# An encoder block on one core: convolution and statistics a batch ahead, and the third bf16 part on GpSimd

## Chip, cores and metric

The kernel runs on one core of a Trainium2 chip. The metric is the device time of one execution in microseconds. A core has a matrix engine (PE), whose results lie in PSUM; VectorE (DVE), ScalarE (ACT) and GpSimd (POOL) for the rest; and SyncE (SP), which here issues nearly all DMAs. Each engine works through its own instructions in their written order and waits on semaphores.

## What is computed

For 32 batches of 256 x 128 values: a convolution of five taps, a normalised causal attention of 8 heads, and a mixture of 8 experts of which each token takes one.

```python
h = tok(x, W, b)                       # windows of 5 rows, 252 rows left, einsum 'btd,du->btu'
h = h + attn(layernorm(h), ...)        # own layernorm, gamma, beta; 8 heads of 16; causal softmax; w_out
h = h + ffn(layernorm(h), ...)         # softmax router, argmax expert: relu(x W1 + b1) W2 + b2, times its probability
```

All is float32. Scores come from bf16 matmuls, for which q and k are each written as a sum of three bf16 parts.

## The kernel before

The first stage is a pipeline over the 32 batches, one batch a step, each engine with its own `step(i)`. In step `i` an engine works on several batches at once: batch `i` is convolved, normalised and projected, `j = i-1` is split into parts, `n = i-2` has its scores and row maxima, `s = i-3` its maxima transposed, `b = i-4` its exponentials, `u = i-5` its output projection, `r` and `q` the router. Steps run over the heads `hd` 0 to 7, and the code of a step says after which head each piece of work is issued. A second stage gathers the tokens of each expert in tiles of 128.

The pieces that matter here, by name and line:

- PE `conv` (L1017): ten matmuls for batch `i`, five after the scores of head 0 and five after head 1. `x_transpose` (L1008) of the batch to come after head 3, `z3_transpose` (L1139) after head 4, `project_qk` (L1036) after head 6. `scores` (L1059 to L1063) of head 0 waits for the six stacks of its batch (`stack_in`).
- DVE `tokens`, `token_stats`, `token_moments` (L783 to L796): h and its moments. `normalise` (L803) makes z. `row_max` (L745) reads the scores. `first_rest` (L778) is q, k minus their first part, `third_parts` (L771) the rest minus the second part. `residual_moments` (L835, L836) closes on the maxima of head 7 in DVE's order.
- ACT copies out of PSUM: `xT_copy` (L576), `nmaxT_copy` (L612), and the exponentials (L570). The first and second parts are casts there (L595, L599).
- POOL `keep_causal` (L478), one select a head, needs that head's exponential. `norm_factors` (L488 to L496) waits for the moments of batch `i`, `norm_factor2` (L512 to L517) for those of `residual_moments`, `add_bias` is L503, `scatter` (L528) two indirect DMAs.
- SP, in each step in this order: x of a coming batch; the splits of batch `j` to DRAM, first, second and third part, each after a wait for its part (L380); the maxima of batch `s` into Q (L387); the six stacks of batch `j` from DRAM into Q and K (L400), of which the fifth also waits for the third split to land. No later one overtakes an earlier one:

```python
for n, part, out_sem in ((0, part1, split_out), (1, part2, split_out), (2, part3, third_out)):
    wait(sp, part, b)
    sp.dma_start(splits[d, 2 - n:4 + n:1 + 2 * n].rearrange("s p t -> p s t"), split(d, n)).then_inc(out_sem[d], 16)
```

The functions that the change touches:

Of the kernel before, what the change touches and what calls it, by code (L numbers as in the profile page):

```python
# [22 lines left out]
ALU = mybir.AluOpType  # L23
# [9 lines left out]
def build(nc, x, tok_w, tok_b, w_qkv, w_out, b_out, gamma, beta, w_r, b_r, w_1, b_1, w_2, b_2, out):  # L33
# [28 lines left out]
    with ExitStack() as ctx:  # L62
# [370 lines left out]
        def _(pool):  # L433
            g = nc.gpsimd
# [72 lines left out]
            def norm_factor2(b):  # L507
# [8 lines left out]
                wait(pool, pool_rstd2, b)  # L516
                g.tensor_tensor(neg_mz2[0:HALF, c], neg_m2[0:HALF], rstd2[0:HALF, c], ALU.mult).then_inc(rstd2_sb, 1)  # L517

            def scatter(b, n):

                c = b.r % 4
                if n == 0:
                    wait(pool, slot_sb, b)
                    wait(pool, gate_sb, b)
                    wait(pool, id_sb, b)
                    wait(pool, z3_sb, b, per=2)
                    wait_apart(pool)
                g.indirect_dma_start(bins, bass.IndirectOffsetOnAxis(ap=slot[0:HALF, c, n:n + 1], axis=0),  # L528
                                     rec[0:HALF, c, n, :], None, bounds_check=E * BIN - 1,
                                     oob_is_err=False).then_inc(scattered[b.r % 4], 16)  # L530

            def step(i):
                b, u, q = i.lag(4), i.lag(5), i.lag(7)
                for hd in range(HEADS):
                    if hd == 2 and i.live():
                        norm_factors(i)
                    if b.live():
                        keep_causal(b, hd)
                    if hd == 3 and q.live():
                        scatter(q, 0)  # L540
                    if hd == 5 and q.live():
                        scatter(q, 1)
                    if hd == 7:
                        if u.live():
                            norm_factor2(u)
                        if i.live():
                            add_bias(i)
# [15 lines left out]
        def _(act):  # L563
# [91 lines left out]
            def step(i):  # L655
                s, b, u, r = i.lag(3), i.lag(4), i.lag(5), i.lag(6)
                for hd in range(HEADS):
                    if hd == 2:
                        if u.live():
                            oT_copy(u)  # L660
                        if s.live():
                            nmaxT_copy(s)
                    if hd == 3 and i.lag(1).live():
                        v_copy(i.lag(1))
                    if hd == 4 and i.lag(-1).live():
                        xT_copy(i.lag(-1))
                    if hd == 5 and r.live():
                        z3T_copy(r)
                    if hd == 6 and u.live():
                        cT_copy(u)  # L670
                    if hd == 7 and i.live():
                        qk_copy(i)
                    if b.live():
                        exp_scores(b, hd)
                    if hd == 0 and i.lag(1).live():
                        second_parts(i.lag(1))
                    if hd == 3 and r.live():
                        normalise2(r)
                    if hd == 6 and i.live():
                        zT_copy(i)  # L680
                        residual(i)
                    if hd == 7 and r.live():
                        logit_exp(r)
# [21 lines left out]
        def _(dve):  # L705
# [56 lines left out]
            def max_part2(b):  # L762
# [1 line left out]
                wait(dve, nmp2, b)  # L764
                v.tensor_tensor(nmax[0:HALF, c, 0:2, 2, :], nmax[0:HALF, c, 0:2, 1, :], upper(nmax[0:HALF, c, 0:2, 1, :]),
                                ALU.subtract).then_inc(nmp3, 1)

            def third_parts(b):
                wait(dve, part2, b)
                wait_dma(dve, third_out, b.lag(2))  # L770
                v.tensor_tensor(split(b.r % 2, 2), rest[:, b.r % 2], split(b.r % 2, 1),  # L771
                                ALU.subtract).then_inc(part3, 1)

            def first_rest(b):
                c = b.r % 2
# [128 lines left out]

            def step(i):

                j, n, u, r, q = i.lag(1), i.lag(2), i.lag(5), i.lag(6), i.lag(7)

                def turn(*work):
                    for stage, b, *rest_of in work:  # L910
                        if b.live():
                            stage(b, *rest_of)

                turn((row_max, n, 0), (third_parts, j), (exp_sum, q), (record_gate, q))
                turn((row_max, n, 1))
                turn((tokens, i), (row_max, n, 2), (positions, q), (token_stats, i), (own_position, q), (token_moments, i))
                if isinstance(i.k, int) and i.n == 0:
                    fold_biases()
                turn((slot_sum, q), (row_max, n, 3), (slot_number, q))
                turn((prob_sums, u), (divide, u), (row_max, n, 4))  # L920
                if isinstance(i.k, int) and i.n < 2:

                    v.memset(K[ROWS:MROWS, 2 * i.n:2 * i.n + 2], 1.0).then_inc(s_fill, 1)
                turn((row_max, n, 5), (normalise, i, 0), (normalise, i, 1), (record_id, r))
                turn((row_max, n, 6), (logit_bias, r), (logit_max, r))
                turn((residual, u), (logit_diff, r), (row_max, n, 7), (hits, r), (residual_stats, u), (first_hit, r),
                     (second_max, n), (residual_moments, u), (one_expert, r), (max_part1, n), (first_rest, i), (max_part2, n))

            pipeline(dve, step)


# [54 lines left out]
        def _(pe):  # L986
# [15 lines left out]
            def x_transpose(b):  # L1002
                wait_dma(pe, x_in, b)

                wait(pe, v_sb, b.lag(2))
                wait(pe, h2_sb, b.lag(7))
                for n in range(2):
                    last = tp(ps[:, M0, n * 128:(n + 1) * 128], xt[:, b.r % 4, n, :], ident[:])  # L1008
                last.then_inc(xT_ps, 1)

            def conv(b, n):
                if n == 0:
                    wait(pe, xT_sb, b)

                    wait(pe, zT_sb, b.lag(1))
                for k in range(TAPS):
                    last = mm(ps[0:HALF, M1, n * D:(n + 1) * D], xT[:, b.r % 2, n * HALF + k:(n + 1) * HALF + k],  # L1017
                              tok_w_sb[:, k, :], start=(k == 0), stop=(k == TAPS - 1))
                if n == 1:
                    last.then_inc(conv_ps, 1)  # L1020

            def z_transpose(b):
                wait(pe, z_sb, b, per=2)

                wait(pe, h_sb, b)
                for n in range(2):
                    last = tp(ps[:, M1, n * HALF:(n + 1) * HALF], z[0:HALF, b.r % 2, n, :], ident[0:HALF, 0:HALF])
                last.then_inc(zT_ps, 1)
# [9 lines left out]

            def project_v(b):

                wait(pe, h2_sb, b.lag(5))
                wait(pe, xT_sb, b.lag(-1))
                for n in range(2):
                    last = mm(ps[0:HALF, M0, n * D:(n + 1) * D], zT[:, b.r % 2, n * HALF:(n + 1) * HALF], w_v[:],
                              start=True, stop=True)
                last.then_inc(v_ps, 1)
# [69 lines left out]
            def c_transpose(b):  # L1116
                wait(pe, cn_sb, b)

                wait(pe, xT_sb, b.lag(-6))
                wait(pe, z3T_sb, b.lag(1))  # L1120
                for n in range(2):
                    last = tp(ps[:, M0, n * HALF:(n + 1) * HALF], cn[0:HALF, b.r % 2, n, :], ident[0:HALF, 0:HALF])
                last.then_inc(cT_ps, 1)
# [8 lines left out]
            def z3_transpose(b):  # L1132
                wait(pe, z3_sb, b, per=2)

                wait(pe, xT_sb, b.lag(-7))
                wait(pe, v_sb, b.lag(-5))
                wait(pe, h2_sb, b)
                for n in range(2):
# [29 lines left out]
            pe.wait_ge(s_ident, 1)  # L1168
            x_transpose(Row(0, 0))
            pe.wait_ge(tokeniser_in, 32)  # L1170

            def step(i):
                j, n, s, b, u, r, q = i.lag(1), i.lag(2), i.lag(3), i.lag(4), i.lag(5), i.lag(6), i.lag(7)
                for hd in range(HEADS):
# [7 lines left out]
                        logits(r)  # L1182
                    if n.live():
                        scores(n, hd)
                    if hd < 2 and i.live():
                        conv(i, hd)
                    if hd == 1:
                        if isinstance(i.k, int) and i.n == 0:
                            fold_biases()
                        if u.live():  # L1190
                            values(u, 1)
                    if hd == 2 and j.live():
                        project_v(j)
                    if hd == 3:
                        if u.live():
                            heads_transpose(u)
                        if i.lag(-1).live():
                            x_transpose(i.lag(-1))
                    if hd == 4 and r.live():
                        z3_transpose(r)  # L1200
                    if hd == 5 and u.live():
                        c_transpose(u)
                    if hd == 6:
# [61 lines left out]
```

## Time and profile before

| | us |
|---|---|
| median of 3 runs | 585.27 |
| lowest, highest | 580.66, 586.75 |
| profiled execution (its span) | 581.36 (579.6) |

| engine | busy us | share of the span |
|---|---|---|
| PE (its weight loads) | 476.1 (397.6) | 82% (69%) |
| DVE | 419.8 | 72% |
| POOL | 382.1 | 66% |
| ACT | 346.7 | 60% |

The profile is of one execution. Busy shares are means over the start, the even part of the pipeline, its end and the expert stage; what limits one stage is read in that stage. The chain of work is followed back from the last instruction to whatever released each one. Matmuls overlap, so a matmul's own duration is longer than the distance to the next.

### The profile page before, as it was taken

The numbers are of one execution on the slowest core, as the hardware profiler recorded it, in microseconds if no ns is written. First come the engines' busy times: TensorE is split into PE (matmuls) and PEld (weight loads), VectorE is DVE, ScalarE is ACT, GpSimd is POOL, SyncE is SP. The second block draws the span as 40 slices with busy tenths as digits, with TensorE's granted clock in tenths as the row PEclk, the third lists the DMA queues.
The fourth block names the chain that finished last, engine by engine and source line by source line (L and its number), as shares of the span: only waits on it lengthen the run. The fifth ranks groups of instructions, "written<-read, shape, count | busy, mean of one in ns | idle before, by whom it ended". The sixth has DMA issues, their size and how long they took to land.

```text
span 579.6 us, 17485 instructions
## 1 busy us (share of the span) xinstructions
PE 476.1 (82%) x4393; PEld 397.6 (69%) x4393; DVE 419.8 (72%) x1588; ACT 346.7 (60%) x910; POOL 382.1 (66%) x766
## 2 busy tenths in 40 slices
PE   5468899999999999999999999999978518686750
PEld 4456778888788888888887888887655317566640
DVE  3555677888888888888888888888875446666650
ACT  1223667777776777777677777777757206554520
POOL 4112355677778778777867777776868415777774
PEclk9677899999999999999999999999999658977875
DMA  3134354354444434444433444433421146555520
GB/s 82 37 112 121 101 147 137 110 169 127 142 128 121 118 109 133 130 132 126 120 114 118 134 131 125 122 117 100 127 67 36 40 129 178 160 148 159 149 84 15
DMA packets 67456, 67.44 MB, mean 116 GB/s; under 512 B 35139, under 2 KB 58447, under 8 KB 67410
## 3 DMA queue, kind: packets, MB, share of 16 engines
q1 hardware_dynamic: 60498, 53.92, 32.6%
q0 software_dynamic: 6336, 12.47, 6.8%
q10 hardware_dynamic: 576, 0.53, 0.3%
q8 instruction: 19, 0.31, 0.3%
q14 instruction: 27, 0.22, 0.1%
HBM read 40.46 MB, written 26.48 MB: 115 GB/s over the span
## 4 chain that ended last, share of the span: by engine, by line
PE 56%; issue 11%; DVE 8%; DMA 8%; ACT 7%; POOL 3%; SPq 2%; DVEq 2%; POOLq 0%; ACTq 0%
PE ps L1017 13%; PE ps L1036 6%; PE ps L1088 6%; PE ps L1075 4%; DMA out_dram<-y,tile_in 4%; PE ps L1061 3%; PE ps L1063 3%; ACT rec L642 3%; PE ps L1059 2%; PE ps L1091 2%; PE ps L1139 2%; DVEq L304 2%; DMA K<-splits 2%; PE ps L1128 2%; PE ps L1149 2%
## 5 line engine op out<-in xcount | busy, mean ns | idle before, releaser
L745 DVE TENSOR_REDUCE nmax<-ps 126x3 f32<-126x378 f32 x256 | 139.3, 546 | 54.8 <-PE ps L1063 51.8
L570 ACT ACTIVATE P<-ps 126x378 f32<-126x378 f32 x256 | 123.3, 485 | 8.8 <-PE ps L1077 8.6
L478 POOL TENSOR_SCALAR_AFFINE_SELECT P<-P 126x252 f32<-126x252 f32 x256 | 102.8, 424 | 17.3 <-ACT P L570 15.4
L555 POOL DMA_INDIRECT out_dram<-y,tile_in x70 | 70.0, 999 | 35.1 <-DVE y L980 19.6
L1017 PE MATMUL ps<-tok_w_sb,xT 128*126 128x128 f32 x640 | 86.6, 286 | 1.6 <-DMA tok_b_sb<-in_L_tok_b_dram 1.6
L528 POOL DMA_INDIRECT bins<-rec,slot x64 | 67.2, 1051 | 24.9 <-issue 15.8
L1017 PEld LDWEIGHTS ps<-tok_w_sb,xT 128*126 128x126 f32 x640 | 81.7, 202 | 2.2 <-DMA tok_b_sb<-in_L_tok_b_dram 2.0
L1075 PE MATMUL ps<-Q,K 99*126 99x252 bf16 x256 | 73.1, 287 | 0.1
L1063 PE MATMUL ps<-causal,ident_bf 126*126 126x252 bf16 x256 | 70.6, 276 | 0.0
L1061 PE MATMUL ps<-K,Q 96*126 96x252 bf16 x256 | 70.5, 275 | 0.0
L1059 PE MATMUL ps<-K,Q 96*126 96x126 bf16 x256 | 59.0, 231 | 4.3 <-DMA K<-splits 3.5
L488 POOL TENSOR_SCALAR var_e<-mv 126x2 f32<-126x2 f32 x32 | 6.1, 192 | 77.9 <-DVE mv L796 77.9
L1077 PE MATMUL ps<-Q,K 99*126 99x126 bf16 x256 | 55.6, 218 | 0.0
L1230 PE MATMUL ps<-tT,expert 128*128 128x128 f32 x140 | 38.1, 361 | 19.9 <-DVE expert L966 19.9
L1230 PEld LDWEIGHTS ps<-tT,expert 128*128 128x128 f32 x140 | 26.2, 234 | 27.8 <-DVE expert L966 24.6
L699 ACT ACTIVATE hidT<-ps,expert 128x128 f32<-128x128 f32 x70 | 25.7, 368 | 32.0 <-PE ps L1230 29.8
L966 DVE COPY expert<-experts 128x385 f32 x70 | 25.3, 365 | 25.7 <-issue 25.7
L1075 PEld LDWEIGHTS ps<-Q,K 99*126 99x126 bf16 x256 | 34.8, 136 | 10.9 <-issue 6.2
L1088 PE MATMUL ps<-P,V 126*32 126x252 f32 x512 | 41.4, 396 | 1.1 <-POOL P L478 1.0
L617 ACT COPY oT<-ps 128x504 f32<-128x504 f32 x32 | 18.5, 579 | 39.2 <-PE ps L1091 39.2
L1059 PEld LDWEIGHTS ps<-K,Q 96*126 96x126 bf16 x256 | 35.0, 137 | 6.9 <-DMA K<-splits 4.4
L590 ACT ACTIVATE qk<-ps,qk_bias 128x252 f32<-128x252 f32 x64 | 26.7, 468 | 17.4 <-PE ps L1036 17.4
(163 smaller groups left out, 1276.9 us busy)
## 6 DMA issues: line engine op xcount, KB each, us to landing
splits<-parts SPq DMA_DIRECT2D x96, 126.0 KB, 2.5
Q<-splits SPq DMA_DIRECT2D x96, 126.0 KB
K<-splits SPq DMA_DIRECT2D x96, 126.0 KB
tile_in<-bins SPq DMA_DIRECT2D x70, 129.0 KB, 2.1
xt<-in_x_dram SPq DMA_DIRECT2D x32, 128.0 KB, 2.5
out_dram<-y,tile_in POOLq DMA_INDIRECT x70, 2.3
experts<-in_L_ffn_W_dram SPq DMA_DIRECT2D x2, 512.0 KB
bins<-rec,slot POOLq DMA_INDIRECT x64
```

The costliest lines, as they stand in the source:

```text
L478: g.affine_select(out=diag, in_=diag, compare_op=ALU.is_ge, fill=0.0, base=0, pattern=[[0, 2], [1, HALF]], channel_multiplier=-1).then_inc ...
L528: g.indirect_dma_start(bins, bass.IndirectOffsetOnAxis(ap=slot[0:HALF, c, n:n + 1], axis=0), rec[0:HALF, c, n, :], None, bounds_check=E * ...
L555: g.indirect_dma_start(out.rearrange("b t u -> (b t) u"), bass.IndirectOffsetOnAxis(ap=tile_in[:, t.r % RING, IDCOL:REC].bitcast(I32), axi ...
L570: a.activation(P[0:HALF, hd, :], ps[0:HALF, TRN + hd % 2, 0:TRI], ACT.Exp).then_inc(exp_sb, 1)
L745: v.tensor_reduce(nmax[0:HALF, b.r % 2, :, 0, hd], ps[0:HALF, NAT + hd % 2, 0:TRI].rearrange("p (c s) -> p c s", c=3), AX.X, ALU.max, nega ...
L1017: last = mm(ps[0:HALF, M1, n * D:(n + 1) * D], xT[:, b.r % 2, n * HALF + k:(n + 1) * HALF + k], tok_w_sb[:, k, :], start=(k == 0), stop=(k ...
L1059: mm(ps[0:HALF, bank, 0:HALF], Q[0:ROWS, c, hd, 0:HALF], K[0:ROWS, c, hd, 0:HALF], start=True, stop=False, skip_group_check=True)
L1061: mm(ps[0:HALF, bank, HALF:TRI], Q[0:ROWS, c, hd, HALF:T], K[0:ROWS, c, hd, :], start=False, stop=False, skip_group_check=True)
L1063: mm(bass_diag(ps[0:HALF, bank, 0:TRI]), ident_bf[0:HALF, 0:HALF], causal[0:HALF], start=False, stop=True, skip_group_check=True).then_inc ...
L1075: mm(ps[0:HALF, bank, 0:T], K[0:MROWS, c, hd, 0:HALF], Q[0:MROWS, c, hd, :], start=True, stop=True, skip_group_check=True)
L1088: mm(ps[32 * g:32 * g + 32, AV, s * T:(s + 1) * T], V[0:HALF, c, 0, 4 * s + g, :], P[0:HALF, 4 * s + g, 0:T], start=True, stop=False, skip ...
L1230: mm(ps[:, 2 + c, 0:128], expert[:, b.r % 4, 0:D], tT[:, c, :], start=True, stop=True).then_inc(hid_ps, 1)
```

## The change

The first batch's convolution, h and moments are done ahead of the pipeline, and step `i` then works on those of batch `i+1`. On PE `x_transpose` of the next batch now follows head 1, its `conv` heads 3 and 4. On ACT `xT_copy` moves from head 4 to head 2, between `oT_copy` and `nmaxT_copy`. On DVE `normalise` moves from head 5 to head 3, `tokens` and its statistics to heads 5 and 6 for the next batch, and `third_parts` is gone. On POOL `norm_factors` moves from head 2 to head 1 and `third_parts` follows it, with the same operands. Waits that guarded the shared PSUM banks are changed to match. In the first two steps the memset of K now stands ahead of the folded biases and behind `normalise`.

```diff
@@ POOL @@
+            def third_parts(b):
+                wait(pool, part2, b)
+                wait_dma(pool, third_out, b.lag(2))
+                wait_apart(pool)
+                g.tensor_tensor(split(b.r % 2, 2), rest[:, b.r % 2], split(b.r % 2, 1), ALU.subtract).then_inc(part3, 1)
...
-                    if hd == 2 and i.live():
+                    if hd == 1 and i.live():
                         norm_factors(i)
+                    if hd == 1 and i.lag(1).live():
+                        third_parts(i.lag(1))
                     if b.live():
                         keep_causal(b, hd)
@@ ACT @@
                         if u.live():
                             oT_copy(u)
+                        if i.lag(-1).live():
+                            xT_copy(i.lag(-1))
                         if s.live():
                             nmaxT_copy(s)
...
-                    if hd == 4 and i.lag(-1).live():
-                        xT_copy(i.lag(-1))
@@ DVE @@
+                t = i.lag(-1)
+                turn((row_max, n, 0), (exp_sum, q), (record_gate, q))
                 turn((row_max, n, 1))
+                turn((row_max, n, 2), (positions, q), (own_position, q))
+                turn((slot_sum, q), (row_max, n, 3), (slot_number, q), (normalise, i, 0), (normalise, i, 1))
+                turn((prob_sums, u), (divide, u), (row_max, n, 4))
...
+                turn((tokens, t), (row_max, n, 5), (record_id, r), (token_stats, t))
+                turn((token_moments, t), (row_max, n, 6), (logit_bias, r), (logit_max, r))
                 turn((residual, u), (logit_diff, r), (row_max, n, 7), (hits, r), (residual_stats, u), (first_hit, r),
-                     (second_max, n), (residual_moments, u), (one_expert, r), (max_part1, n), (first_rest, i), (max_part2, n))
+                     (second_max, n), (residual_moments, u), (one_expert, r), (max_part1, n), (max_part2, n), (first_rest, i))
@@ PE @@
-                    if hd < 2 and i.live():
-                        conv(i, hd)
...
                         if u.live():
                             values(u, 1)
+                        if i.lag(-1).live():
+                            x_transpose(i.lag(-1))
...
                         if i.lag(-1).live():
-                            x_transpose(i.lag(-1))
-                    if hd == 4 and r.live():
-                        z3_transpose(r)
+                            conv(i.lag(-1), 0)
+                    if hd == 4:
+                        if r.live():
+                            z3_transpose(r)
+                        if i.lag(-1).live():
+                            conv(i.lag(-1), 1)
```

On POOL, before, from the last selects of one step into the next (a row that stands for several in a run ends in x2 or x3):

```order
L478 AFFINE_SELECT P<-P 126x2x126 [waits exp_sb] x2
L512 TENSOR_SCALAR neg_m2<-mv2 126x2 [waits mv2_sb,z3_sb]
L513 TENSOR_SCALAR var2_e<-mv2 126x2
L515 TENSOR_TENSOR rstd2<-var2_e,neg_half 126x2 [waits pool_var2]
L517 TENSOR_TENSOR neg_mz2<-neg_m2,rstd2 126x2 [waits pool_rstd2]
L503 TENSOR_TENSOR base<-base_h,o_bias 126x256 [waits base_part]
L478 AFFINE_SELECT P<-P 126x2x126 [waits exp_sb] x2
L488 TENSOR_SCALAR var_e<-mv 126x2 [waits base_part,mv_sb,z_sb]
```

The same stretch of POOL after the change, from behind the last selects on:

```order
L512 TENSOR_SCALAR neg_m2<-mv2 126x2 [waits mv2_sb,z3_sb]
L513 TENSOR_SCALAR var2_e<-mv2 126x2
L515 TENSOR_TENSOR rstd2<-var2_e,neg_half 126x2 [waits pool_var2]
L517 TENSOR_TENSOR neg_mz2<-neg_m2,rstd2 126x2 [waits pool_rstd2]
L503 TENSOR_TENSOR base<-base_h,o_bias 126x256 [waits base_part]
L478 AFFINE_SELECT P<-P 126x2x126 [waits exp_sb]
L488 TENSOR_SCALAR var_e<-mv 126x2 [waits base_part,mv_sb,z_sb]
L489 TENSOR_SCALAR neg_m<-mv 126x2
L490 TENSOR_SCALAR var_e<-mv 126x2
L493 TENSOR_TENSOR rstd<-var_e,neg_half 126x4 [waits pool_var]
L495 TENSOR_TENSOR neg_mr<-neg_m,rstd 126x2 [waits pool_rstd]
L496 TENSOR_SCALAR one_r<-rstd 126x2
L523 TENSOR_TENSOR parts<-rest,parts 128x2x252 [waits part2,third_out1]
```

The subtraction for the third part (L523) stands behind `norm_factor2`, `add_bias`, one select and `norm_factors`, and ahead of the selects of the other heads.

On PE, before, around head 4 of one step:

```order
L1008 MATMUL ps<-ident,xt 128x128
L1075 MATMUL ps<-Q,K 126x252 [waits nmT_sb,exp_sb]
L1077 MATMUL ps<-Q,K 126x126
L1059 MATMUL ps<-K,Q 126x126 [waits max_sb,slots_moved]
L1061 MATMUL ps<-K,Q 126x252
L1063 MATMUL ps<-causal,ident_bf 126x2x126
L1139 MATMUL ps<-ident,rec 128x126 [waits v_sb,h2_sb,xT_sb,z3_sb]
```

The same place after the change:

```order
L1023 MATMUL ps<-tok_w_sb,xT 126x128 x4
L1080 MATMUL ps<-Q,K 126x252 [waits nmT_sb,exp_sb]
L1082 MATMUL ps<-Q,K 126x126
L1064 MATMUL ps<-K,Q 126x126 [waits max_sb,slots_moved]
L1066 MATMUL ps<-K,Q 126x252
L1068 MATMUL ps<-causal,ident_bf 126x2x126
L1142 MATMUL ps<-ident,rec 128x126 [waits h2_sb,v_sb,z3_sb]
L1142 MATMUL ps<-ident,rec 128x126
L1023 MATMUL ps<-tok_w_sb,xT 126x128 x5
```

The transpose of x has gone ahead to head 1, half of the convolution stands in its place and half behind the transpose of z3, which no longer waits for xT.

## Rows read from the trace of the kernel before

**Rows 1.** Windows by stage: length, busy us (instructions) by engine, clock, DMA share, GB/s.
```profile
core 0: us, PE busy (x) PEld busy (x) DVE busy (x) ACT busy (x) POOL busy (x), PEclk, DMA share, GB/s
0.00:80.00 80.00, 55.64 (x361) 45.98 (x361) 44.98 (x114) 29.71 (x69) 23.75 (x76) 0.83 0.32 91
94.00:383.00 289.00, 277.63 (x2893) 236.59 (x2894) 248.37 (x963) 214.56 (x551) 220.48 (x478) 1.00 0.43 127
```

**Rows 2.** Chain of work, projection of q and k: start, length, piece; 24 such rows.
```profile
93.95 1.12 PE ps L1036 x4
...
383.78 1.12 PE ps L1036 x4
```

**Rows 3.** Timeline of PE in one step: start, length, instruction, [idle before <- releaser].
```profile
208.83 0.27 PE L1063 MATMUL ps<-causal,ident_bf 126*126 126x252 bf16 x1
...
210.03 0.22 PE L1059 MATMUL ps<-K,Q 96*126 96x126 bf16 x1
...
217.10 0.43 PE L1139 MATMUL ps<-ident,rec 126*128 126x126 f32 x2 [0.33 <-ACT xT L576]
...
222.60 0.22 PE L1059 MATMUL ps<-K,Q 96*126 96x126 bf16 x1
```

**Rows 4.** Timeline of SP's DMA issues in the same step.
```profile
213.40 0.36 SPq L380 DMA_DIRECT2D splits<-parts  x1
214.95 0.84 SPq L387 DMA_DIRECT2D Q<-nmaxT  x1
216.06 0.61 SPq L400 DMA_DIRECT2D Q<-splits  x1
...
219.27 0.59 SPq L400 DMA_DIRECT2D K<-splits  x1
```

**Rows 5.** Chain of work where PE waited for the last stack: issue, time to landing.
```profile
80.91 2.83 DMA K<-splits
...
420.20 4.74 DMA K<-splits
```

**Rows 6.** Timeline of DVE in the same step.
```profile
209.14 0.55 DVE L745 TENSOR_REDUCE nmax<-ps 126x3 f32<-126x378 f32 x1 [0.67 <-PE ps L1063]
...
210.42 0.15 DVE L836 BATCH_NORM_AGGREGATE mv<-stats 126x2 f32<-126x6 f32 x1
...
211.14 0.69 DVE L778 TENSOR_TENSOR rest<-qk,parts 128x504 f32<-128x504 f32 x1
...
212.51 0.68 DVE L771 TENSOR_TENSOR parts<-rest,parts 128x504 bf16<-128x504 f32 x1
```

**Rows 7.** Timeline of POOL in the same step.
```profile
211.15 0.72 POOL L512 TENSOR_SCALAR neg_m<-mv 126x2 f32<-126x2 f32 x1
...
213.01 0.23 POOL L517 TENSOR_TENSOR neg_mz<-neg_m,rstd 126x2 f32<-126x2 f32 x1
...
216.47 0.19 POOL L488 TENSOR_SCALAR var_e<-mv 126x2 f32<-126x2 f32 x1 [1.82 <-DVE mv L796]
...
218.52 0.19 POOL L496 TENSOR_SCALAR one_r<-rstd 126x2 f32<-126x2 f32 x1
```

**Rows 8.** Timeline of ACT: the exponential of head 7.
```profile
210.08 0.48 ACT L570 ACTIVATE P<-ps 126x378 f32<-126x378 f32 x1
```

**Rows 9.** Durations by line, ns min/median/max, first and last start, shapes.
```profile
L495 POOL TENSOR_TENSOR neg_mr<-neg_m,rstd x32: 194/196/198, 13.6 to 408.3; 126x2 f32<-126x2 f32 x32
L503 POOL TENSOR_TENSOR base<-base_h,o_bias x32: 719/726/734, 20.4 to 415.5; 126x256 f32 x20, 126x256 f32<-126x256 f32 x12
L512 POOL TENSOR_SCALAR neg_m<-mv x32: 185/606/723, 84.8 to 456.8; 126x2 f32<-126x2 f32 x32
L478 POOL TENSOR_SCALAR_AFFINE_SELECT P<-P x256: 393/405/952, 60.5 to 448.7; 126x252 f32<-126x252 f32 x128
```

**Rows 10.** Windows at the end of the pipeline, PE idle in the first.
```profile
422.00:424.00 2.00, 0.00 (x0) 0.00 (x0) 1.15 (x9) 0.49 (x1) 1.45 (x5) 1.00 0.46 141
424.00:426.00 2.00, 1.02 (x12) 0.85 (x16) 0.49 (x2) 0.33 (x1) 0.87 (x3) 1.00 0.02 5
```

More of the change, by code:

```diff
@@ L766, in max_part2 @@
                                 ALU.subtract).then_inc(nmp3, 1)
[L768 to L772, printed above, removed]
             def first_rest(b):
@@ L905, in step @@
             def step(i):
-                j, n, u, r, q = i.lag(1), i.lag(2), i.lag(5), i.lag(6), i.lag(7)
+                n, u, r, q = i.lag(2), i.lag(5), i.lag(6), i.lag(7)
                 def turn(*work):
@@ L912, in turn @@
                             stage(b, *rest_of)
-                turn((row_max, n, 0), (third_parts, j), (exp_sum, q), (record_gate, q))
+                t = i.lag(-1)
+                turn((row_max, n, 0), (exp_sum, q), (record_gate, q))
                 turn((row_max, n, 1))
[L916 to L919, printed above, removed]
+                turn((row_max, n, 2), (positions, q), (own_position, q))
+                turn((slot_sum, q), (row_max, n, 3), (slot_number, q), (normalise, i, 0), (normalise, i, 1))
                 turn((prob_sums, u), (divide, u), (row_max, n, 4))
@@ L923, in step @@
                     v.memset(K[ROWS:MROWS, 2 * i.n:2 * i.n + 2], 1.0).then_inc(s_fill, 1)
-                turn((row_max, n, 5), (normalise, i, 0), (normalise, i, 1), (record_id, r))
-                turn((row_max, n, 6), (logit_bias, r), (logit_max, r))
+                if isinstance(i.k, int) and i.n == 0:
+                    fold_biases()
+                turn((tokens, t), (row_max, n, 5), (record_id, r), (token_stats, t))
+                turn((token_moments, t), (row_max, n, 6), (logit_bias, r), (logit_max, r))
                 turn((residual, u), (logit_diff, r), (row_max, n, 7), (hits, r), (residual_stats, u), (first_hit, r),
-                     (second_max, n), (residual_moments, u), (one_expert, r), (max_part1, n), (first_rest, i), (max_part2, n))
+                     (second_max, n), (residual_moments, u), (one_expert, r), (max_part1, n), (max_part2, n), (first_rest, i))
+            tokens(Row(0, 0))
+            token_stats(Row(0, 0))
+            token_moments(Row(0, 0))
             pipeline(dve, step)
@@ L1003, in x_transpose @@
                 wait_dma(pe, x_in, b)
-                wait(pe, v_sb, b.lag(2))
                 wait(pe, h2_sb, b.lag(7))
@@ L1013, in conv @@
                     wait(pe, xT_sb, b)
-                    wait(pe, zT_sb, b.lag(1))
+                    wait(pe, h_sb, b.lag(1))
+                    wait(pe, zT_sb, b.lag(2))
                 for k in range(TAPS):
@@ L1023, in z_transpose @@
                 wait(pe, z_sb, b, per=2)
-                wait(pe, h_sb, b)
+                wait(pe, h_sb, b.lag(-1))
                 for n in range(2):
@@ L1039, in project_v @@
             def project_v(b):
-                wait(pe, h2_sb, b.lag(5))
-                wait(pe, xT_sb, b.lag(-1))
+                wait(pe, xT_sb, b.lag(-2))
                 for n in range(2):
@@ L1117, in c_transpose @@
                 wait(pe, cn_sb, b)
-                wait(pe, xT_sb, b.lag(-6))
                 wait(pe, z3T_sb, b.lag(1))
@@ L1133, in z3_transpose @@
                 wait(pe, z3_sb, b, per=2)
-                wait(pe, xT_sb, b.lag(-7))
                 wait(pe, v_sb, b.lag(-5))
@@ L1170, in _ @@
             pe.wait_ge(tokeniser_in, 32)
+            conv(Row(0, 0), 0)
+            conv(Row(0, 0), 1)
             def step(i):
@@ L1184, in step @@
                         scores(n, hd)
-                    if hd < 2 and i.live():
-                        conv(i, hd)
+                    if hd == 5 and isinstance(i.k, int) and i.n == 0:
+                        fold_biases()
                     if hd == 1:
-                        if isinstance(i.k, int) and i.n == 0:
-                            fold_biases()
                         if u.live():
                             values(u, 1)
+                        if i.lag(-1).live():
+                            x_transpose(i.lag(-1))
                     if hd == 2 and j.live():
```

## Prediction

> **What bounds the kernel now.** I read the windows by stage first. From 94 to 383 us the pipeline turns at an even pace: PE is busy 277.63 of 289 us at full clock, DVE 248.37 and POOL 220.48 [rows 1]. The chain of work gives the pace: the projection of q and k starts at 93.95 us and, 23 steps later, at 383.78 [rows 2], 12.60 us a step; the step that I read closely takes 12.57. The share of PE is 12.07 us of that, so PE sets the end here, with 0.5 us a step to win. That idle time lies around the transpose L1139, which waits for the copy of xT on ACT [rows 3]. The expert stage at the end is not touched by the change.
>
> The second thing to read is what stands just behind PE. Scores of head 0 start at 222.60 [rows 3] and need all six stacks of Q and K. SP issues the last of these at 219.27 [rows 4], 3.33 us earlier. From that issue to the landing the chain shows 2.83 us where it was quickest and 4.74 us at its slowest [rows 5]. So the stacks land with a few tenths to spare at most: **a stack that is issued later is a wait of PE**, nearly one for one.
>
> **The change, part by part.** All times are those of the step read in the rows; I call the end of the scores of head 7, 208.83 + 0.27 = 209.10 [rows 3], the start.
>
> The convolution, the statistics and xT move a batch ahead. They issue the same matmuls and the same DVE and ACT work. What it buys: POOL's wait for the moments at L488 (1.82 us in this step [rows 7]) goes, and the wait of L1139. Its price on PE is nothing, since the ten matmuls of a step are all still there, and the worth is at most the 0.5 us above. nmaxT, which held SP from 213.76 to 214.95 [rows 4], also comes earlier, as PE reaches the maxima's transpose without 20 convolution records ahead of it.
>
> The third parts leave DVE: 0.68 us a step, ending at 213.19 [rows 6]. DVE is not the bound, so this is worth nothing by itself. On POOL the instruction is not in the trace. Nearest rows: an add of two inputs over 256 columns takes 0.726 us and one over 2 columns 0.196 [rows 9], so 2.09 ns a column and 0.20 + 502 x 0.00209 = 1.24 us for 504. Below: 0.81 us, twice the one-input select over 252 columns (0.405 [rows 9]). Above: twice the add, 1.45. I take 1.24, as it is the same kind of instruction. The Trainium skill (GPSIMD Engine Reference, Performance versus the Vector engine) has such an addition take 1.96 times as long on GpSimd as on VectorE; by that 0.68 us would become 1.33 (an estimate), and the sum would move by 0.05 us a step.
>
> What decides is where the third part ends now. POOL works in order, and ahead of it in its row stand select 7, the four instructions of norm_factor2, add_bias, select 0 and the six of norm_factors.
> - Select 7 needs exponential 7, which ends at 210.08 + 0.48 = 210.56 [rows 8], and norm_factor2 needs the moments of L836, at 210.57 [rows 6]. Both hang on the start and neither moves. Select 7 at 0.40 ends at 211.0.
> - norm_factor2 ran from 211.15 to 213.24. Its first instruction took 0.72 there, 0.61 in the median [rows 7, 9], so 1.97: 212.97.
> - add_bias 0.73 [rows 9]: 213.70. Select 0: 214.1.
> - norm_factors, from 216.47 to 218.71 [rows 7], 2.24 us: now without its wait, 216.3.
> - Third part 1.24: **217.55, where DVE had it at 213.19**.
>
> The 0.72 us of L512 tell of one more price. It ends at 211.87, just after DVE's subtraction L778 of two SBUF tensors (211.14 to 211.83) [rows 6, 7]: the one waited for the other. The Trainium skill (SBUF — State Buffer, SBUF: two separate sides) calls the pair of ports shared by VectorE and GpSimd an exclusive lock that an instruction holds to its end; the trace agrees in this place. A third part that starts behind L778 would end up to 0.69 us later; I leave that for the upper bound.
>
> Now SP. It issues the third split, then Q<-nmaxT, then the stacks, in that order. The third split followed its data by 0.21 us (213.19 to 213.40) and takes 0.36; Q<-nmaxT takes 0.84 and will be waiting; from the first stack's issue to the last are 3.21 us [rows 4]. With 0.1 between these: 217.55 + 0.2 + 0.36 + 0.1 + 0.84 + 0.1 + 3.2 = 222.35 for the last stack, 3.1 us later than before. With 3.2 us to the landing (between 2.83 and 4.74, close to the 3.33 that must suffice today) scores of head 0 can start at 225.55, 16.45 us behind the start. Before it was 222.60.
>
> This is a loop over two steps: the end of head 7 in step i-1 sets third part and stacks of batch i-1, whose head 0 opens in step i+1. From head 0 to the end of head 7 PE takes 12.57 - 0.93 = 11.64 us [rows 3], and 11.1 with the wait at L1139 gone. Two steps are thus 16.45 + 11.1 = 27.55 us, **13.78 a step against 12.57: 1.2 us more**. It holds where norm_factor2 and the third parts are both live, steps 6 to 32: 27 x 1.2 = 32.4 us.
>
> The first steps. PE is busy for 55.64 of the first 80 us [rows 1]; there z waits for moments and POOL in turn, which the batch ahead shortens. Against that the K memset now stands ahead of the folded biases. Between nothing and 6 us, I take 2 off. The extra instructions ahead of the loop are the first batch's own, moved.
>
> Sum: 581.4 (the profiled execution) + 32.4 - 2 = 611.8. That execution lies 3.9 us under the median of 585.27, so for a median I say 614.
>
> **Bounds.** Low: third part 0.81, L512 at 0.19 [rows 9], landing 2.83: the way shrinks by 0.43 + 0.42 + 0.37 to 15.2; (15.2 + 11.1) / 2 = 13.15, 0.6 a step, 16 us; with 6 off, 592. High: third part 1.45, the lock's 0.69, L512 at 0.72, landing 4.4, near its upper end: 18.65 + 11.64 = 30.3, 15.15 a step, 70 us: 651.
>
> **Rivals.**
> *The third part is in time* (faster). If the way from the start to head 0 is under 2 x 12.57 - 11.1 = 14.0 us, the loop doesn't bind and the step falls to PE's own 12.07: 27 x 0.5 and the 2 us off the first steps give 566 for the profile, 569 for a median. It needs a third part that ends at 215.1, 2.4 us earlier. For it: POOL loses its longest wait, and its work of 220.48 / 23 = 9.6 us and 1.24 fits a step with room [rows 1]. Against it: the room lies behind the third part, not ahead of it; both events that open the row of instructions are late ones. Chance 0.11.
> *It cancels* (within 1%). The way is near 14.2 to 14.6 us and the wait costs what the batch ahead brings: 580 to 590. It needs the low bound of each price and something more. Chance 0.09.
> *The wait grows.* The lock and a slow landing together, or a clock that falls. After the wait at the end of the pipeline, with PE idle from 422 to 424 us, the granted clock stayed at its upper level [rows 10], so I don't expect this for waits near 2 us. 651 and over. Chance 0.08.
> *Forecast.* The loop over two steps, 592 to 645: 0.72.
>
> **How the numbers follow.** The predicted time is the forecast's, 614; 592 to 645 leaves out the first two rivals and the last, so I let the range begin at 590, where a part of the cancelling case lies. About 1% (6 us) is what a measurement of this kernel can tell from no change. Faster by more: 0.11; within: 0.09; slower: 0.80.
>
> **What would show it.** Right: PE waits at the first score matmul (L1064) for the DMA of the stacks in nearly every step, some 1.7 us; steps of 13.2 to 14.5 us between 94 and 383; the third part on POOL near 1.24 us, starting right behind L496 and ending some 8.4 us behind head 7; SP waiting for POOL ahead of the third split; no wait of POOL at L488. Wrong: a third part that ends under 6 us behind head 7, or stacks that land 2 us after their issue, which would free PE; a clock below its upper level between 94 and 383 would make it worse than said.

## The result and the profile after

| | before | after |
|---|---|---|
| median of 4 runs | 582.96 us | 658.72 us |
| lowest, highest | 577.73, 586.75 | 653.42, 661.31 |
| ratio, with its 95% interval | | 1.132 [1.119, 1.145] |
| profiled execution (its span) | 581.36 (579.6) | 657.40 (655.3) |

The kernel is slower by 76 us. The direction was forecast; the size was not: 658.72 lies above the range of 590 to 645.

The page of the changed kernel: busy time, two strips of the 40 slices, the shares of the chain that ended last, and the group of the first score matmuls.

```profile
PE 513.3 (78%) x4393; PEld 421.0 (64%) x4393; DVE 400.4 (61%) x1556; ACT 354.3 (54%) x910; POOL 415.7 (63%) x798
...
PE   5578989697979797979797987979797853777760
...
PEclk9588999879989888989897989797988965988785
...
PE 37%; DMA 13%; issue 12%; POOL 12%; SPq 11%; DVE 6%; ACT 5%; DVEq 2%; POOLq 1%; ACTq 0%
...
L1064 PE MATMUL ps<-K,Q 96*126 96x126 bf16 x256 | 61.9, 242 | 58.7 <-DMA K<-splits 56.4
```

PE issues as many matmuls as before and is busy for 37 us longer, and the granted clock, nines throughout the pipeline before, now reads 8 or 7 in many slices. The strip of PE reads 9, 7, 9, 7: a wait that comes and goes. The chain of work runs through DMA, POOL and SP's queue, and the scores wait 56.4 us for the stacks of K.

The windows of the changed kernel, with the columns of [rows 1]: first the pipeline, then one pair of steps in pieces.

```profile
94.00:383.00 289.00, 248.71 (x2307) 204.00 (x2299) 186.51 (x754) 176.40 (x439) 199.21 (x410) 0.90 0.37 104
257.00:264.00 7.00, 7.00 (x48) 5.48 (x47) 3.39 (x14) 3.74 (x9) 4.04 (x10) 0.51 0.15 40
264.00:284.00 20.00, 19.61 (x200) 16.60 (x198) 14.87 (x60) 13.72 (x35) 14.13 (x27) 1.00 0.31 92
284.00:288.00 4.00, 0.36 (x7) 0.18 (x3) 1.92 (x11) 1.88 (x5) 2.83 (x7) 0.98 0.85 245
288.00:291.00 3.00, 3.00 (x25) 1.86 (x25) 1.28 (x4) 0.49 (x1) 2.63 (x9) 0.50 0.06 16
```

Where [rows 1] had 277.63 us of PE at a granted clock of 1.00, there are now 248.71 us at 0.90. PE stands from 284 to 288 us, and behind it the granted clock is 0.50 of full, the lower of its two levels (1.2 of 2.4 GHz). The wait before, near 256 us, left the same mark.

PE's timeline of that pair of steps, the answers to [rows 3]: the scores of head 7 that open the loop (L1068, as L1063 before), the heads 0 (L1064) of this step and the next, each step's projection of q, and the scores of the next head 7.

```profile
256.35 0.26 PE L1064 MATMUL ps<-K,Q 96*126 96x126 bf16 x1 [3.69 <-DMA K<-splits]
...
268.93 0.69 PE L1042 MATMUL ps<-zT,w_q 128*128 128x252 f32 x2
...
270.22 0.27 PE L1068 MATMUL ps<-causal,ident_bf 126*126 126x252 bf16 x1
...
271.42 0.22 PE L1064 MATMUL ps<-K,Q 96*126 96x126 bf16 x1
...
281.69 0.69 PE L1042 MATMUL ps<-zT,w_q 128*128 128x252 f32 x2
...
287.97 0.36 PE L1064 MATMUL ps<-K,Q 96*126 96x126 bf16 x1 [3.63 <-DMA K<-splits]
...
298.94 0.69 PE L1042 MATMUL ps<-zT,w_q 128*128 128x252 f32 x2
...
300.23 0.27 PE L1068 MATMUL ps<-causal,ident_bf 126*126 126x252 bf16 x1
```

One projection of q to the next is 12.76 us here, then 17.25: every second step has no wait, the other has all of it. From 127 us on the steps with a wait lie 30 to 33 us apart and wait 3.6 to 5.0 us each. Over 25 steps (6 to 31) the projection of q moves from 92.06 to 484.01 us, 391.95; before it went from 93.95 [rows 2] to 409.80, 315.85. These 76.1 us are the whole loss. The two starts after the change, then the one before:

```profile
92.06 0.69 PE L1042 MATMUL ps<-zT,w_q 128*128 128x252 f32 x2
...
484.01 0.69 PE L1042 MATMUL ps<-zT,w_q 128*128 128x252 f32 x2
```

```profile
409.80 0.69 PE L1036 MATMUL ps<-zT,w_q 128*128 128x252 f32 x2
```

What the way from head 7 (ending at 270.49) to head 0 (287.97) holds, first POOL, then SP's queue, the answers to [rows 7] and [rows 4]:

```profile
272.11 0.40 POOL L478 TENSOR_SCALAR_AFFINE_SELECT P<-P 126x252 f32<-126x252 f32 x1 [2.29 <-ACT P L578]
...
272.49 0.69 POOL L512 TENSOR_SCALAR neg_m<-mv 126x2 f32<-126x2 f32 x1
...
275.68 0.19 POOL L488 TENSOR_SCALAR var_e<-mv 126x2 f32<-126x2 f32 x1
...
277.98 1.24 POOL L523 TENSOR_TENSOR parts<-rest,parts 128x504 bf16<-128x504 f32 x1
```

```profile
271.65 8.01 SPq L380 DMA_DIRECT2D splits<-parts  x3
280.00 0.84 SPq L387 DMA_DIRECT2D Q<-nmaxT  x1
281.20 0.62 SPq L400 DMA_DIRECT2D Q<-splits  x1
...
284.49 0.59 SPq L400 DMA_DIRECT2D K<-splits  x1
```

Between 94 and 383 us SP's waits for the third part (us in total, times, longest) come to:

```profile
SPq L248 <- POOL parts L523: 73.1, 15, 5.0
```

The third part ends at 279.22, 8.73 us behind head 7; SP has been waiting for it inside the run of three splits; the last stack is issued at 284.49 and PE starts 3.48 us later: 17.48 us in all, where the forecast had 16.45 and the kernel before 13.50 (209.10 to 222.60).

### The profile page after: what moved, and what is told of

Its sections match the earlier page's. It is cut to its first block, busy times and chain, and to the rows that moved or that the text cites. A ratio compares the mean times of both kernels' runs of the same rounds, so it can differ in the third digit from the quotient of the medians.

```text
span 655.3 us, 17467 instructions
## 1 busy us (share of the span) xinstructions
PE 513.3 (78%) x4393; PEld 421.0 (64%) x4393; DVE 400.4 (61%) x1556; ACT 354.3 (54%) x910; POOL 415.7 (63%) x798
## 4 chain that ended last, share of the span: by engine, by line
PE 37%; DMA 13%; issue 12%; POOL 12%; SPq 11%; DVE 6%; ACT 5%; DVEq 2%; POOLq 1%; ACTq 0%
DMA K<-splits 9%; PE ps L1023 8%; SPq L400 7%; PE ps L1042 3%; PE ps L1093 3%; DMA out_dram<-y,tile_in 3%; PE ps L1080 3%; PE ps L1068 3%; PE ps L1066 3%; POOL parts L523 2%; PE ps L1064 2%; PE ps L1049 2%; POOL rstd L493 2%; DVEq L304 2%; POOL out_dram L563 2%
## 5 line engine op out<-in xcount | busy, mean ns | idle before, releaser
L1064 PE MATMUL ps<-K,Q 96*126 96x126 bf16 x256 | 61.9, 242 | 58.7 <-DMA K<-splits 56.4
L1023 PE MATMUL ps<-tok_w_sb,xT 128*126 128x128 f32 x640 | 89.6, 293 | 2.1 <-DMA tok_b_sb<-in_L_tok_b_dram 1.6
L1023 PEld LDWEIGHTS ps<-tok_w_sb,xT 128*126 128x126 f32 x640 | 84.7, 209 | 2.9 <-DMA tok_b_sb<-in_L_tok_b_dram 2.0
L1080 PE MATMUL ps<-Q,K 99*126 99x252 bf16 x256 | 77.4, 303 | 1.9
L1064 PEld LDWEIGHTS ps<-K,Q 96*126 96x126 bf16 x256 | 37.2, 145 | 63.1 <-issue 39.7
L1068 PE MATMUL ps<-causal,ident_bf 126*126 126x252 bf16 x256 | 74.8, 292 | 0.0
L1066 PE MATMUL ps<-K,Q 96*126 96x252 bf16 x256 | 74.5, 291 | 0.0
L1093 PE MATMUL ps<-P,V 126*32 126x252 f32 x512 | 47.4, 448 | 1.0 <-POOL P L478 1.0
L1080 PEld LDWEIGHTS ps<-Q,K 99*126 99x126 bf16 x256 | 36.8, 144 | 16.9 <-issue 8.8
L503 POOL TENSOR_TENSOR base<-base_h,o_bias 126x256 f32 (+1 forms) x32 | 23.1, 723 | 26.7 <-ACT base_h L643 26.7
L523 POOL TENSOR_TENSOR parts<-rest,parts 128x504 bf16<-128x504 f32 x32 | 37.8, 1181 | 2.1 <-ACT parts L607 2.1
L1082 PEld LDWEIGHTS ps<-Q,K 99*126 99x126 bf16 x256 | 37.7, 147 | 2.1
```

The source lines that it names most:

```text
L1064: mm(ps[0:HALF, bank, 0:HALF], Q[0:ROWS, c, hd, 0:HALF], K[0:ROWS, c, hd, 0:HALF], start=True, stop=False, skip_group_check=True)
L1066: mm(ps[0:HALF, bank, HALF:TRI], Q[0:ROWS, c, hd, HALF:T], K[0:ROWS, c, hd, :], start=False, stop=False, skip_group_check=True)
L1068: mm(bass_diag(ps[0:HALF, bank, 0:TRI]), ident_bf[0:HALF, 0:HALF], causal[0:HALF], start=False, stop=True, skip_group_check=True).then_inc ...
L1080: mm(ps[0:HALF, bank, 0:T], K[0:MROWS, c, hd, 0:HALF], Q[0:MROWS, c, hd, :], start=True, stop=True, skip_group_check=True)
L1082: mm(ps[0:HALF, bank, T:TRI], K[0:MROWS, c, hd, HALF:T], Q[0:MROWS, c, hd, HALF:T], start=False, stop=True, skip_group_check=True).then_in ...
L1093: mm(ps[32 * g:32 * g + 32, AV, s * T:(s + 1) * T], V[0:HALF, c, 0, 4 * s + g, :], P[0:HALF, 4 * s + g, 0:T], start=True, stop=False, skip ...
```

## Experiments

Three theories were open. **Order:** the third part is late on POOL, and SP holds all stacks behind it. **Clock:** the loop accounts for a part only; the rest is PE's clock, which falls behind each long wait. **Batch ahead:** the moved convolution itself costs time.

**The batch ahead alone.** The changed kernel, with the third part back on DVE and gone from POOL.

```diff
-                    if hd == 1 and i.lag(1).live():
-                        third_parts(i.lag(1))
...
-                turn((row_max, n, 0), (exp_sum, q), (record_gate, q))
+                turn((row_max, n, 0), (third_parts, i.lag(1)), (exp_sum, q), (record_gate, q))
```

> The changed kernel with the third parts back on VectorE, behind the first row maximum; the batch ahead stays. Theory (the late third part makes the loss): the third part ends some 4 us behind head 7 again, no wait for the stacks between 94 and 383 us, a step of 12.1 to 12.7 us and 565 to 585 us in all. Rival (the new order of convolution, xT copy and normalise costs by itself, for steps without a wait take 12.7 us in the changed kernel): 600 us or more, with waits that are not for the stacks.

578.91 us, 0.993 [0.990, 0.997] of before: within 1% of it, a little under, as expected. Its windows and two starts of the projection of q:

```profile
94.00:383.00 289.00, 282.29 (x2865) 233.80 (x2864) 247.16 (x958) 214.54 (x547) 220.86 (x478) 1.00 0.44 126
```

```profile
88.18 0.69 PE L1040 MATMUL ps<-zT,w_q 128*128 128x252 f32 x2
...
404.84 0.69 PE L1040 MATMUL ps<-zT,w_q 128*128 128x252 f32 x2
```

The batch ahead does no harm by itself; the whole loss comes with the third part. What it gains comes from the first steps (88.18 against 93.95 at step 6, 5.8 us), not from the even part, where a step takes (404.84 - 88.18) / 25 = 12.67 us against 12.63. The waits there suggest why. Before, between 94 and 383 us, PE and its weight loads waited 6.6 and 11.4 us for xT at L1139; those waits are gone, but PE's weight loads now wait for ACT in other places:

```profile
PEld ps L1078 <- ACT P L570: 8.2, 20, 0.5
...
PEld ps L1047 <- ACT xT L576: 7.6, 23, 0.4
```

**The third part on POOL alone.** The kernel before, with the third part gone from DVE and on POOL behind `norm_factors`, which stays in its old place (head 2).

```diff
                     if hd == 2 and i.live():
                         norm_factors(i)
+                    if hd == 2 and i.lag(1).live():
+                        third_parts(i.lag(1))
...
-                turn((row_max, n, 0), (third_parts, j), (exp_sum, q), (record_gate, q))
+                turn((row_max, n, 0), (exp_sum, q), (record_gate, q))
```

> The kernel before with the third parts on GpSimd behind norm_factors, nothing done ahead. Theory (what counts is the way from the third part's place to the stacks): norm_factors waits here for moments that come of this step's own convolution, 6.2 us behind the scores of head 0; 2.5 us of factors, 1.2 of subtraction and 8.75 to the landing give 18.6 us from head 0 to the next head 0, a loop over one step. 18.6 to 20.5 us a step, 737 to 790 us. Rival (the price is the work on GpSimd, 1.2 us a step, and its port): 600 to 660 us, as in the changed kernel.

810.39 us, 1.389 [1.381, 1.397]. PE waits in every step, since here the factors wait for the moments of the convolution of the same step (3.90 us), so the loop closes in one step of about 20 us. PE's and POOL's rows:

```profile
334.96 0.36 PE L1061 MATMUL ps<-K,Q 96*126 96x126 bf16 x1 [5.29 <-DMA K<-splits]
...
343.17 0.19 POOL L488 TENSOR_SCALAR var_e<-mv 126x2 f32<-126x2 f32 x1 [3.90 <-DVE mv L798]
...
355.12 0.36 PE L1061 MATMUL ps<-K,Q 96*126 96x126 bf16 x1 [4.91 <-DMA K<-splits]
```

So the two halves of the change don't add: the batch ahead is worth 4 us beside the old third part and 152 us beside the new one. The step, 20.4 us over steps 6 to 31, lies in the range that was expected, the time above it. The clock between 94 and 383 us is 0.84, a sign that the clock has a share too.

**The third part ahead of the factors.** The changed kernel, with two calls on POOL exchanged, which takes the 2.3 us of `norm_factors` from the way.

```diff
-                    if hd == 1 and i.live():
-                        norm_factors(i)
                     if hd == 1 and i.lag(1).live():
                         third_parts(i.lag(1))
+                    if hd == 1 and i.live():
+                        norm_factors(i)
```

> The changed kernel with the third part ahead of norm_factors on GpSimd, not behind. The same work. Theory: the way from head 7 to the next but one head 0 falls from 17.5 by the 2.3 us of the factors to 15.2; with 11.6 us from head 0 to head 7 at full clock, 26.8 us for two steps, 13.4 each: about 600 us, and up to 615 if the clock still falls. Rival (the price is the work on GpSimd and its port, wherever it stands): 640 to 660 us.

600.25 us, 1.029 [1.023, 1.035], as expected. Its windows, and its waits between 94 and 383 us (us in total, times, longest):

```profile
94.00:383.00 289.00, 271.07 (x2767) 225.16 (x2767) 229.75 (x901) 209.70 (x527) 234.09 (x480) 1.00 0.43 122
```

```profile
DVE z L805 <- POOL rstd L493: 25.3, 22, 1.2
...
PE ps L1064 <- DMA K<-splits: 15.1, 18, 1.4
```

2.3 us less on the way bring 58 us. The loop alone would give 27 x 2.3 / 2 = 31: the waits are now spread over the steps, at most 1.4 us each, and the clock stays at its upper level. What is left is still the same loop, and z waits longer for the factors (7.0 us in the changed kernel).

**PE kept busy in the wait.** To part loop and clock: the changed kernel with 24 matmuls ahead of the wait of every second step, into PSUM columns that nothing reads. It adds work and takes none away.

```diff
+                    if hd == 0 and i.r % 2 == 1 and n.live() and (not isinstance(i.k, int) or i.n > 5):
+                        filler()
                     if n.live():
                         scores(n, hd)
```

> The changed kernel with 24 matmuls of 252 columns ahead of the wait for the stacks in every odd step from step 7 on, whose results nobody reads: some 2.5 us of work where PE now idles 3.6 us or more. Theory (the loss is about 48 us of waits and some 28 us of matmuls at the lower clock behind them): the granted clock stays at its upper level between 94 and 383 us, the wait that is left is near 1 us, and the time falls to 628 to 642 us though work is added. Rival (the clock costs nothing, since the loop is set by GpSimd, SP and the stacks): 655 us or more, up to 690 if the matmuls add to the wait.

627.97 us, 1.077 [1.070, 1.083]: **30.7 us faster than the changed kernel, with more to do**, at the lower edge of what the theory expected. Windows, and PE's timeline of one pair of steps:

```profile
94.00:383.00 289.00, 272.36 (x2771) 232.19 (x2770) 204.06 (x824) 192.52 (x482) 215.71 (x442) 0.99 0.40 113
```

```profile
253.21 0.27 PE L1068 MATMUL ps<-causal,ident_bf 126*126 126x252 bf16 x1
...
267.16 2.74 PE L1174 MATMUL ps<-causal,ident_bf 126*126 126x252 bf16 x24
...
271.16 0.26 PE L1064 MATMUL ps<-K,Q 96*126 96x126 bf16 x1 [1.25 <-DMA K<-splits]
...
281.93 0.27 PE L1068 MATMUL ps<-causal,ident_bf 126*126 126x252 bf16 x1
```

The way is what it was (253.48 to 271.16, 17.68 us). Head 0 to the end of head 7 now takes 271.16 to 282.20, 11.04 us; the changed kernel took 287.97 to 300.50 for it, 12.53, and 12.5 to 15.7 over the nine such steps from 127 to 393 us, 13.76 in the mean. These 2.7 us in two steps, over 23 steps, are 31 us: what the filler wins.

**Stacks not held behind the third part.** The changed kernel with another order on SP: first and second split, the four stacks that need no third part, the third split, Q<-nmaxT, the last two stacks.

```diff
+                    split_to_dram(0, part1, split_out)
+                    split_to_dram(1, part2, split_out)
...
+                    for n in range(4):
+                        stack(n)
+                    split_to_dram(2, part3, third_out)
...
+                    wait_dma(sp, third_out, b)
+                    for n in range(4, len(STACKS)):
+                        stack(n)
```

> The changed kernel with another order on SP alone: the four stacks that need only the first and second parts go ahead of the third split, then the third split, the maxima, and the two stacks that need it. GpSimd's order stays. Theory (the late third part costs by what SP holds back behind it): the way from the third part's end to the landing of the last stack falls from 8.75 to some 6.2 us (0.2 to the split's issue, 2.4 to its landing, 0.7 for two issues, 2.9 to the landing), so that the two steps take 8.7 + 6.2 + 11.7 = 26.6 us, 13.3 each: 592 to 608 us. Rival (the work on GpSimd and its port, or the DMA traffic itself, sets the pace): 640 us or more.

608.90 us, 1.045 [1.039, 1.051], just over what was expected. The way from the end of the third part to head 0, and the windows of the earlier and the later half of the pipeline:

```profile
341.68 1.24 POOL L527 TENSOR_TENSOR parts<-rest,parts 128x504 bf16<-128x504 f32 x1
...
343.01 0.37 SPq L380 DMA_DIRECT2D splits<-parts  x1
...
346.16 0.58 SPq L389 DMA_DIRECT2D K<-splits  x1
...
349.12 0.26 PE L1068 MATMUL ps<-K,Q 96*126 96x126 bf16 x1 [0.76 <-DMA K<-splits]
```

```profile
94.00:230.00 136.00, 124.12 (x1174) 104.03 (x1173) 95.75 (x384) 89.94 (x224) 98.48 (x204) 0.92 0.41 116
230.00:383.00 153.00, 142.94 (x1497) 121.04 (x1496) 117.90 (x481) 112.93 (x284) 126.93 (x261) 1.00 0.43 121
```

From the end of the third part to head 0 are 6.2 us, where the changed kernel takes 8.75 (279.22 to 287.97). In the later half every step waits 0.5 to 1.3 us and takes 12.95 at full clock; in the earlier half three steps wait 2.25 to 2.53 us, the clock falls behind them, and they take 14.2 us from head 0 to the end of head 7, where the others take 11.0 to 11.8. One kernel shows the loop in both forms, with waits in some steps alone and with a wait in each.

**Both orders together.** The two edits above, joined.

> Both: the third part ahead of norm_factors on GpSimd and the four stacks ahead of the third split on SP. Theory: the way is 17.5 - 2.3 - 2.5 = 12.7 us, under the 13.5 from which the loop would bind (2 x 12.57 - 11.6), so no wait for the stacks, and a step as in the kernel with the third parts on VectorE and the convolution ahead (12.68 us): 572 to 588 us. Rival (a price of the subtraction on GpSimd that is not one of its place): 592 us or more.

617.54 us, 1.063 [1.055, 1.071], slower than either. The theory missed. The time lies in the rival's range, but not for the rival's reason: the subtraction takes 1.14 us here too, and with the same order on POOL the kernel above took 600.25. The third part and the chain of waits:

```profile
326.26 1.14 POOL L527 TENSOR_TENSOR parts<-rest,parts 128x504 bf16<-128x504 f32 x1
```

```profile
324.57 2.46 DMA splits<-parts
...
329.73 2.67 DMA splits<-parts
...
333.13 3.23 DMA K<-splits
...
336.49 0.26 PE ps L1068
```

The third part is ready at 327.40, but SP issues its split at 329.73, behind four stacks that themselves wait for the first two splits to land. Two round trips to DRAM, which ran side by side, now stand in series: the way from head 7 (ending at 321.19) to head 0 (336.49) is 15.30 us, where 12.7 was expected and the third part ahead alone takes some 15. The order on SP that helped a late third part is no help to an early one. That the kernel is slower still comes in part from its first steps (step 6 starts its projection at 101.06, with the third part ahead alone at 95.07) and from steps at a fallen clock, one of 16.94 us.

**Two tries for the half microsecond.** Both start from the batch ahead alone. One puts the convolution and the statistics of the batch to come in their old places (heads 0 to 2), which needs xT two batches ahead and waits for the shared PSUM banks to match. The other moves `project_v` to head 0 on PE, with `v_copy` behind the first exponential.

The first of them, cut to one line of DVE:

```diff
-                turn((row_max, n, 2), (positions, q), (own_position, q))
+                turn((tokens, t), (row_max, n, 2), (positions, q), (token_stats, t), (own_position, q), (token_moments, t))
```

> Convolution and statistics a batch ahead, but in the places of the kernel before: PE convolves batch i+1 after heads 0 and 1 and transposes x of batch i+2 after head 3; ACT copies xT at head 4, VectorE makes h at head 2; third parts on VectorE. Theory (in the changed order PE meets head 7's exponential and the copy of xT early since the convolution no longer lies ahead of them, which gives back the 0.5 us won): a step of 12.1 to 12.5 us, 563 to 575 us. Rival (PE's own work and the shared DVE and ACT pace take 12.6 us wherever the convolution stands): 575 to 582 us.

596.48 us, 1.023 [1.019, 1.027]: both numbers that were expected are missed. PE waits for work of DVE and ACT that the new places made late:

```profile
PEld ps L1128 <- DVE cn L817: 12.3, 22, 0.7
...
PE ps L1145 <- ACT xT L576: 6.3, 19, 0.3
```

The second, cut to PE's line:

```diff
-                    if hd == 2 and j.live():
+                    if hd == 0 and j.live():
                         project_v(j)
```

> The kernel with the convolution ahead and the third parts on VectorE (12.68 us a step), and the projection of v moved from head 2 to head 0 on PE, its copy on ACT from head 3 to behind the exponential of head 0. Theory (in that kernel PE waits at heads 1 and 2 for head 7's exponential and for the copy of xT, 0.2 and 0.3 us and the weight loads behind them, because the convolution no longer lies ahead of them): work in this place takes the waits away, a step of 12.2 to 12.5 us, 565 to 574 us. Rival (another engine's row sets 12.68, ACT behind head 7 or VectorE's factors): the wait moves and the time stays within 1% of 579 us.

602.81 us, 1.039 [1.031, 1.047], a miss too. `v_copy` waits for the last reader of its buffer, and the second and third parts queue behind it:

```profile
248.50 0.37 ACT L604 COPY V<-ps 126x256 f32<-126x256 f32 x1 [1.15 <-PE ps L1095]
```

Both moved more than the wait that they aimed at, so they don't tell how the half microsecond is to be had.

## Why the forecast was right in kind and wrong in size

1. **PE is the bound, and stacks issued later are a wait of PE.** Right: with the third part back on DVE (578.91) there are two such waits of 0.2 us between 94 and 383 us, with it on POOL ten of 1.8 to 5.0.
2. **Third part 1.24 us.** Right: 1.14 to 1.24, median 1.14. The 1.33 worked out from the Trainium skill (GPSIMD Engine Reference, Performance versus the Vector engine) is above every row here. The measured ratio, 1.14 to 0.68, is 1.7, and it decides.
3. **It ends 8.45 us behind head 7.** Nearly: 8.73. It starts right behind L496, L488 no longer waits, and L512 took 0.69 us, near the 0.61 that were reckoned with, ending at 273.18, again just behind DVE's subtraction of two SBUF tensors (272.46 to 273.13).
4. **The way of 16.45 us.** This term was too small by 1.03: 0.28 in the third part's end, 0.47 on SP (from the end of the third part to the last stack's issue 5.27, not 4.80: it leaves 0.34 and 0.36 us around Q<-nmaxT, where I put 0.1), 0.28 in the landing (3.48, not 3.2). With the filler, which keeps the clock up, it is 17.6 in the median of the steps that have one.
5. **11.1 us from head 0 to the end of head 7.** Right at the upper clock, in a step that waited: 11.04. In steps without a wait it is 11.83 in the changed kernel and 11.75 with the batch ahead alone, so the half microsecond is PE's only when it starts late anyhow. That L1139's wait just goes was wrong; others take its place.
6. **"Two steps are thus 16.45 + 11.1 = 27.55 us, 13.78 a step": the step that failed, by the form and the clock that it took for granted.** The loop is there: with the filler it is 17.6 + 11.05 = 28.65, 14.3 a step, and 14.4 is measured. But it fixes only the sum of two steps. I spread the wait evenly, "in nearly every step, some 1.7 us", and so put the clock at nothing. By my own numbers the wait could as well fall in one step: a step without a wait takes 0.93 + 11.1, so head 0 of the next stands 16.45 - 0.93 - 11.1 - 0.93 = 3.5 us, and the step behind that one has its stacks in time again. That is the form which the kernel took. "Waits near 2 us", for which I didn't expect the clock to fall, became 3.6 to 5.0; behind them the granted clock read 0.50, and head 0 to head 7 took 13.76 us in the mean where the sum had 11.1. This is the larger part of the miss, 30.7 us by the filler's run. Waits of 1.7 us in every step might not have been safe either: with both orders together one of 1.58 us had a fall behind it.
7. **"The wait grows", 0.08.** This rival came true by its second condition, a falling clock. The row that spoke against it [rows 10] shows one wait at the pipeline's end; those that came are longer and come back every 30 us.
8. **The start, 2 us off.** 1.9 (92.06 against 93.95), but by luck: without the late third part it is 5.8. Waits for the stacks, which were reckoned from step 6 on, had taken part of that by then: 2.73 us to 58.69 and 1.31 to 82.73.

The sum, mended: 614, and (17.6 - 16.45) / 2 x 27 = 15.5 for the way, is 629.5 at the upper clock; the filler's run gave 627.97. With 30.7 for the clock, which is the difference between that run and the changed kernel, it is 660; measured 658.72. One slip is in the 614 itself: 611.8 and the 3.9 us by which the profiled execution lay under the median would have been 615.7.

Open: why the changed kernel settles in the alternating form, and the two other orders for the most part in the shared one, was not tried by itself. The trace shows how it began: the first long wait, 4.98 us to 127.81, came behind a last stack that took 5.50 us to land (issued at 122.27), where the later ones took 3.4 to 3.8; what made that one late isn't shown. The fallen clock may keep the form up: between 144 and 460 us head 0 of the steps without a wait comes 18.2 us or more behind the head 7 that opens its loop, later than its stacks need, and with the filler such steps wait again, up to 0.64 us. Nor was a version found in which the batch ahead frees PE in the even part.

## What to carry to other kernels

Work moved to an idle engine must be priced by when it ends in that engine's row, and by all that an in-order queue holds behind it. The subtraction cost 0.5 us more on GpSimd; it ended 4.6 us later behind head 7, and six transfers left later with it. When a pipeline is bound by a loop over two steps, work out both forms, waits shared and waits in every second step, because a wait in one piece can also cost clock. And two repairs of one way need not add, as here: after each, the queue's order has to be read anew.

## What the runs showed of the hardware

- Behind waits of PE of 3.6 to 5.0 us the granted clock read 0.50 to 0.51, and head 0 to head 7 took 12.5 to 15.7 us in place of 11.04. Twenty-four matmuls that compute nothing of use saved 30.7 us.
- The length of a wait alone doesn't tell: with the stacks not held, waits of 2.25 to 2.53 us were enough for a fall, while before, at the end of the pipeline, PE waited 3.00 us for stacks, to 424.98, and the clock stayed [rows 10]. With both orders together a wait of 1.58 us (to 254.42) had a clock of 0.50 behind it, from 255.4 to 262, and a wait of 2.28 us (to 147.56) had none. With the filler one of ten such steps still took 12.50.
- GpSimd's subtraction over 504 columns took 1.14 us in the median against VectorE's 0.68.
